# Flamingo block on one core: the router's steps moved inside the attention, and the tail reordered

## The chip, the core and the metric

One Trainium2 chip; the kernel uses one NeuronCore of it. The metric is device time in microseconds (us). The engines have short names in the text and in the profile: PE (TensorE, matrix products and transposes; PEld is its weight load), ACT (ScalarE), DVE (VectorE), POOL (GpSimd), SP (SyncE, which issues most DMAs). Each engine works through its own queue in order; engines wait for each other on semaphores.

## The reference, cut to what matters

```
x = x + tanh(g) * mlstm(layernorm(x), ctx)
x = x + tanh(g) * bitnet_ffn(layernorm(x))
x = x + tanh(g) * attention(layernorm(x), ctx)      # 16 heads of 64
# mixture of experts, top 2 of 8
xn = layernorm(x)
logits = einsum('bsd,de->bse', xn, gate_w)
top_logits, top_idx = top_k(logits, 2)
top_w = softmax(top_logits)
h = silu(einsum('bsd,edf->ebsf', xn, w1)); y = einsum('ebsf,efd->ebsd', h, w2)
x = x + tanh(g) * sum over the two experts of top_w * y
```

x is 8 batches of 512 tokens with 256 features, in float32. The change concerns the third line and the part of the fourth that is done while the attention runs.

## The kernel before

The program is a row of phases, each a block in which all five engines start and end together: load, mLSTM, BitNet, attention, router, experts, combine. The change lies in the attention phase (`attention_phase`) and the router phase (`router_phase`).

**The attention** runs 8 batches b of 8 steps p (a step is a pair of heads), s = 8b + p. The order of every engine's instructions is written out by hand in one `body(b, w)` per engine. In a step PE does, for four tiles m of 128 queries: `scores(s, p, m)` (4 products into PSUM banks), later `turn(n, m)` (8 transposes of the probabilities), `weigh_v` for the step before, `output` (the product with w_0, in two halves), and `project_q` for the next step. Behind the scores comes a chain of engines: DVE `row_max`, ACT `exponents`, DVE `invert` (the reciprocal of the sums), POOL `divide`, PE `turn`, then `copy_turned` (ACT for one head, DVE for the other). The queries are split into a high and a low part, ACT `q_high` and DVE `q_low`; POOL makes the same of the keys with `k_high` and `k_low`.

**The bank jp.** One PSUM bank, `jp` (at_proj in the trace), takes the result of `project_q` in every step, and is read by `q_high` and then `q_low`; after `q_low` it is free until the next step's `project_q`. In that time the same bank is borrowed for other work: `turn_xn` (transposes of the next batch's normalized x, two sets of four, read by ACT `xn_high` and DVE `xn_low`), and the router's `turn_rows` (two sets, read by ACT `copy_rows_T`), `make_logits` (read by DVE `take_logits`) and `ranks` (read by DVE `places`). Every borrower waits for `q_lo`, and the next `project_q` for the borrower's reader.

**The router's work** on a finished batch r is spread over the steps of the following batches. DVE has it in the class `Routing`: `statistics`, `aggregate`, `normalize` (writes rt.rows), `take_logits`, `best_two`, `count`, `places`, `slots` (the row numbers to send to). POOL has it in `Sending`: `inverse_deviation`, `renumber`, then `first` (four indirect DMAs, the scatters of 128 rows each into expert_in), `shift` (changes the rows' numbers) and `second` (four more scatters). Before the change batch b does for r = b - 1: statistics in p1, aggregate in p2, normalize in p3, both sets of turn_rows in p4, make_logits in p7; and for r = b - 2: best_two in p0, count and ranks in p1, slots in p2, scatters two a step in p3, p4, p6 and p7 and shift in p5. The next batch's own normalization has token_stats in p4, normalize in p5 and both sets of turn_xn in p6.

**The router phase** finishes what is left for the last two batches, r = 6 and r = 7. SP loads the experts' weights (w1, w2), then writes padding rows into expert_in: first one block, then, once DVE has set `pads_ready`, one for each of the 8 experts. ACT rounds w1 to its high part, DVE makes the low part with `weights_lo` and then computes the table of blocks. The experts phase starts when all engines are done.

The lines that the prediction names in the trace: L1510 and L1511 scores, L1519 turn, L1496 project_q, L1553 turn_rows, L1490 turn_xn, L1561 make_logits, L1568 and L1569 ranks, L1532 weigh_v, L1542 output; L1753 row_max, L1747 invert, L1760 DVE's and L1682 ACT's copy_turned, L1740 q_low, L1735 xn_low, L1768 add_out; L2016 row.normalize, L2022 take_logits, L1997 statistics; L1878 divide, L1892 k_low, L2111 scatter, L2101 shift and renumber; L2255 weights_lo; L2175 and L2177 the loads of w1 and w2, L2183 the padding rows, L2353 the experts' first loads.

## Time and profile before

| what | value |
|---|---|
| median of 3 runs | 1922.37 us (1921.46 to 1925.57) |
| profiled execution, its own time | 1920.85 us |
| span of that execution, first to last instruction | 1919.0 us |
| PE busy | 1637.5 us, 85% |
| DVE busy | 1260.0 us, 66% |
| ACT busy | 951.2 us, 50% |
| POOL busy | 911.1 us, 47% |
| mean granted clock of PE | 0.933 |

The attention runs from about 551 to 1545 us of the span, the router phase from 1545.5 to about 1592.7, the experts from there. Busy time counts instructions that compute; an engine that stands in a wait is idle. The clock is given as a share of full speed. Times in the timeline are from the span's start.

### The profile page before, as it was taken

Reading aid. Unit: us, or ns where it says so; the run is one execution under the profiler, and the core shown is the slowest. Engines: PE = TensorE matmul, PEld = TensorE weight load, DVE = VectorE, ACT = ScalarE, POOL = GpSimd, SP = SyncE. Lnnn points to the kernel's source line nnn. Section 1 sums busy time; section 2 is a strip of 40 time slices with the busy share of each in tenths; the row PEclk is TensorE's granted clock in tenths of the full one; section 3 lists DMA queues with packets and bytes.
Section 4 is the critical chain, followed back from the end, with each engine's and each line's share of the span. In section 5 each row is a group of like instructions: output and inputs, shape, how many; then the busy total and the mean of one; then the engine's idle time right before and its main releaser. Section 6 shows DMA issues by size and latency. Waiting matters only on the chain. (4 is left out here: it accounts for less than half of the span.)

```text
span 1919.0 us, 33533 instructions
## 1 busy us (share of the span) xinstructions
PE 1637.5 (85%) x10234; PEld 1304.9 (68%) x10251; DVE 1260.0 (66%) x2844; ACT 951.2 (50%) x2068; POOL 911.1 (47%) x1048
## 2 busy tenths in 40 slices
PE   5576639999969999999999999999999927999990
PEld 3366627777757777777777777777777725888880
DVE  5556846767657787777787877778778753434435
ACT  2244336666556666666666566666566621222220
POOL 2023254343346665566676666666666632222220
PEclk9787769999989999999999999999999967999995
DMA  6255124444342222222222122222221062222218
GB/s 233 85 128 105 50 99 152 163 148 169 140 160 81 58 72 72 72 84 61 75 83 86 54 92 80 78 67 77 83 81 61 29 214 82 69 71 68 69 60 265
DMA packets 115904, 190.83 MB, mean 99 GB/s; under 512 B 13312, under 2 KB 57472, under 8 KB 113472
## 3 DMA queue, kind: packets, MB, share of 16 engines
q1 hardware_dynamic: 104496, 167.29, 28.0%
q0 software_dynamic: 6480, 17.74, 2.5%
q10 hardware_dynamic: 4800, 4.20, 0.7%
q8 instruction: 68, 1.11, 0.3%
q14 instruction: 60, 0.49, 0.1%
HBM read 130.22 MB, written 58.89 MB: 99 GB/s over the span
## 5 line engine op out<-in xcount | busy, mean ns | idle before, releaser
L1878 POOL TENSOR_SCALAR xnT<-xnT,at_inverse_sums 128x512 f32<-128x512 f32 x512 | 349.0, 697 | 330.5 <-DVE at_inverse_sums L1747 323.6
L1519 PE MATMUL at_turned<-ident,xnT 128*128 128x128 f32 x2048 | 271.5, 275 | 10.3 <-POOL xnT L1878 10.0
L1519 PEld LDWEIGHTS at_turned<-ident,xnT 128*128 128x128 f32 x2048 | 241.6, 142 | 51.2 <-POOL xnT L1878 16.9
L1674 ACT ACTIVATE xnT<-at_scores_b,at_neg_max 128x512 f32<-128x512 f32 x256 | 176.7, 690 | 182.5 <-DVE at_neg_max L1753 180.8
L1753 DVE TENSOR_REDUCE at_neg_max<-at_scores_b 128x1 f32<-128x512 f32 x256 | 174.7, 682 | 44.0 <-PE at_scores_b L1511 43.1
L1674 ACT ACTIVATE xnT<-at_scores_a,at_neg_max 128x512 f32<-128x512 f32 x256 | 175.4, 685 | 0.5
L1753 DVE TENSOR_REDUCE at_neg_max<-at_scores_a 128x1 f32<-128x512 f32 x256 | 174.1, 680 | 1.0 <-PE at_scores_a L1511 1.0
L2379 POOL DMA_INDIRECT expert_result<-ex_y,ex_result_numbers x71 | 68.2, 961 | 217.1 <-DVE ex_result_numbers L2485 161.4
L1892 POOL TENSOR_TENSOR at_k_lo_twice<-at_k_raw,at_k_hi_twice 128x512 fp32r<-128x512 f32 x128 | 161.5, 1287 | 2.0 <-POOL rt_rows L2101 1.3
L2460 ACT ACTIVATE ex_hidden<-ex_h_psum 128x512 f32<-128x512 f32 x71 | 42.4, 597 | 206.6 <-PE ex_h_psum L2410 206.6
L1510 PE MATMUL at_scores_b<-at_k_hi_twice,at_q_stack 128*128 128x512 f32 x256 | 137.4, 537 | 2.7 <-DVE at_q_stack L1740 2.7
L2426 PE MATMUL ex_y_psum<-route_w,ex_hidden_T 128*128 x568 | 134.5, 380 | 0.9 <-DVE ex_hidden_T L2475 0.9
L1760 DVE COPY at_probs_T<-at_turned 128x512 f32<-128x512 f32 x128 | 87.1, 680 | 72.9 <-PE at_turned L1519 72.9
L1542 PE MATMUL at_out<-at_w,at_o_T 128*128 128x256 f32 x512 | 131.9, 380 | 1.5 <-DVE x_res L1768 0.8
L1760 DVE COPY xnT<-at_turned 128x512 f32<-128x512 f32 x128 | 87.1, 681 | 69.1 <-PE at_turned L1519 69.1
L1532 PE MATMUL at_out<-at_probs_T,at_v 128*64 128x256 f32 x1024 | 117.6, 382 | 1.1 <-DVE x_res L1768 1.1
L1532 PE MATMUL at_out<-xnT,at_v 128*64 128x256 f32 x1024 | 117.6, 382 | 0.0
L1682 ACT ACTIVATE at_probs_T<-at_turned 128x512 f32<-128x512 f32 x128 | 76.5, 597 | 69.8 <-PE at_turned L1519 69.7
L2426 PEld LDWEIGHTS ex_y_psum<-route_w,ex_hidden_T 128*128 128x128 f32 x568 | 102.4, 190 | 12.2 <-issue 1.1
L1682 ACT ACTIVATE xnT<-at_turned 128x512 f32<-128x512 f32 x128 | 76.4, 597 | 66.7 <-PE at_turned L1519 65.9
L1768 DVE SCALAR_TENSOR_TENSOR x_res<-at_out,tanh_gates,x_res 128x512 f32<-128x512 f32 x128 | 95.2, 744 | 16.2 <-PE at_out L1542 14.7
L2470 DVE TENSOR_TENSOR ex_rows_T_lo<-ex_rows_turned,ex_rows_T_hi 128x256 fp32r<-128x256 f32 x71 | 30.1, 424 | 113.5 <-ACT ex_rows_T_hi L2453 113.5
(304 smaller groups left out, 3793.7 us busy)
## 6 DMA issues: line engine op xcount, KB each, us to landing
at_k_raw<-k_rows SPq DMA_DIRECT2D x256, 128.0 KB
v_rows<-bn_v_out SPq DMA_DIRECT2D x32, 512.0 KB, 2.8
k_rows<-bn_k_out SPq DMA_DIRECT2D x32, 512.0 KB, 2.9
at_w_q<-wq_halves SPq DMA_DIRECT2D x64, 256.0 KB, 2.9
at_v<-v_rows SPq DMA_DIRECT2D x16, 1024.0 KB, 4.8
ex_rows<-expert_in SPq DMA_DIRECT2D x72, 128.5 KB, 2.1
gate_raw_weights<-M_rows SPq DMA_DIRECT2D x16, 512.0 KB, 6.5
x_res<-in_x SPq DMA_DIRECT2D x8, 512.0 KB, 5.0
```

Source lines behind the costliest of these rows:

```text
L1510: pe.matmul(bank[:], qs[:, u, hd, q], kh[:, u, hd, :], start=True, stop=False)
L1519: last = pe.transpose(tp[hd][:, j, :], pr[:, m, hd, j * P:(j + 1) * P], k.ident[:])
L1532: last = pe.matmul(op[HALVES[hd], g * 2 * P:(g + 1) * 2 * P], v[:, p // GP_, j, at:at + HD], pT[p % 2][:, g, hd, j, :], start=(j == 0), st ...
L1542: last = pe.matmul(op[:, t * D:(t + 1) * D], oT[:, (2 * g + t) * P:(2 * g + t + 1) * P], w0[:, p, :], start=True, stop=True)
L1674: act.activation(pr[:, m, hd, :], bank[:], ACT.Exp, bias=nmax[:, m, hd:hd + 1], accum_out=sums[:, m, hd:hd + 1]).then_inc(exped, 1)
L1682: act.activation(pT[u][:, m // 2, 0, :, at], tp[0][:], ACT.Copy).then_inc(a_copied, 1)
L1753: dve.tensor_reduce(nmax[:, m, hd:hd + 1], bank[:], AX.X, ALU.max, negate=True).then_inc(maxed, 1)
L1760: dve.tensor_copy(pT[u][:, m // 2, 1, :, at], tp[1][:]).then_inc(b_copied, 1)
L1768: dve.scalar_tensor_tensor(out=xs, in0=op[:].rearrange("p (t e) -> p t e", t=2), scalar=k.tg[:, 2:3], in1=xs, op0=ALU.mult, op1=ALU.add).t ...
L1878: pool.tensor_scalar(pr[:, m, hd, :], pr[:, m, hd, :], rinv[:, m, hd:hd + 1], 1.0, ALU.mult, ALU.mult).then_inc(normed, 1)
L1892: last = pool.tensor_tensor(kl[:, u, hd, :], kr[:, u, hd, :], kh[:, u, hd, :].bitcast(F32), ALU.subtract)
L2426: last = pe.matmul(yp[u][:], hT[:, u, f, :], ro.w2[:, bass.ds(e, 1), f, :], start=(f == 0), stop=(f == FC - 1))
```

## The change

No instruction of the arithmetic is added or taken away; parts are moved to other steps, `best_two` is cut in two (`best_two` and `masks`), and batch 6's routing moves from the router phase into the attention's last batch and its end. After the change, batch b does for r = b - 1: statistics and aggregate in p1, normalize in p2, turn_rows in p2 and p3 (one set each), make_logits in p4, best_two at the end of p5, masks in p6, count at the end of p6, ranks in p7; for r = b - 2: slots in p0, scatters one a place in p0 to p2, shift in p3, scatters in p3 to p5. The next batch has token_stats in p3 and one set of turn_xn in each of p5 and p6. All borrowers of jp stand behind `turn(n + 1, 1)`, the second transposes after weigh_v. The diff, cut to its core:

```diff
                 def turn_rows(r, w, c, s):
                     if c == 0:
                         pe.wait_ge(rt.normed, r + 1)
-                        pe.wait_ge(q_lo, s + 2)
-                    else:
-                        pe.wait_ge(rt.copied, DC * r + 1)
+                    pe.wait_ge(q_lo, s + 2)
...
                         if new:
                             pe.wait_ge(q_lo, s + 1)
-                            if p + 1 == PAIRS:
-                                pe.wait_ge(xn_lo, DC * (b + 2))
                             if p == 0 and r2:
-                                pe.wait_ge(rt.step, RS * (b - 2) + 1)
-                            if p == 2 and r2:
                                 pe.wait_ge(rt.step, RS * (b - 2) + 12)
+                            if p in (3, 4) and r1:
+                                pe.wait_ge(rt.copied, DC * (b - 1) + p - 2)
                             if p == 5 and r1:
-                                pe.wait_ge(rt.copied, DC * b)
+                                pe.wait_ge(rt.step, RS * (b - 1) + 1)
+                            if p in (6, 7) and not last:
+                                pe.wait_ge(xn_lo, DC * (b + 1) + p - 5)
...
-                        if p == 1 and r2:
-                            ranks(b - 2, s)
+                        scores(s, p, 3)
+                        turn(n + 1, 1)
+                        if p in (2, 3) and r1:
+                            turn_rows(b - 1, 1 - w, p - 2, s)
                         if p == 4 and r1:
-                            turn_rows(b - 1, 1 - w, 0, s)
-                        if p == 6 and not last:
-                            pe.wait_ge(q_lo, s + 2)
-                            turn_xn(b + 1, 0, jp[:])
-                        if p == 7 and r1 and not last:
...
                             make_logits(b - 1, s)
-
-                        scores(s, p, 3)
-                        turn(n + 1, 1)
-                        if p == 4 and r1:
-                            turn_rows(b - 1, 1 - w, 1, s)
-                        if p == 6 and not last:
-                            pe.wait_ge(xn_lo, DC * (b + 1) + 1)
-                            turn_xn(b + 1, 1, jp[:])
+                        if p in (5, 6) and not last:
+                            pe.wait_ge(q_lo, s + 2)
+                            turn_xn(b + 1, p - 5, jp[:])
+                        if p == 7 and r1:
+                            ranks(b - 1, min(s, NSTEP - 2))
...
                         exponents(n + 3, 3)
                         copy_turned(n + 1, 1, u, s)
-                        if p == 4 and r1:
-                            copy_rows_T(b - 1, 1)
-                        if p == 6 and not last:
-                            xn_high(b + 1, 1, 1 - w, jp[:])
+                        if p in (2, 3) and r1:
+                            copy_rows_T(b - 1, p - 2)
+                        if p in (5, 6) and not last:
+                            xn_high(b + 1, p - 5, 1 - w, jp[:])
...
                         if old:
                             add_out(b if p >= 1 else b - 1, s - 1, 0)
+                        if p == 1 and r1:
+                            row.aggregate(b - 1)
+                        if p == 3 and not last:
+                            mean_and_var(b + 1)
+                        if p == 5 and r1:
+                            row.best_two(b - 1)
+                        if p == 6 and r1:
+                            row.count(b - 1)
...
                     copy_turned(NP - 1, 3, s % 2, s)
+                    row.slots(B - 2)
                     add_out(B - 1, s - 1, 1)
...
-                        if p == 3 and r1:
+                        divide(n, 0)
+                        if p == 2 and r1:
                             send.inverse_deviation(b - 1)
                             send.renumber(b - 1)
...
+                        if p == 1 and r2:
+                            send.first(b - 2, (1,))
+                        if p == 3 and r2:
                             send.shift(b - 2)
-                        if r2 and p in (6, 7):
-                            send.second(b - 2, (2 * (p - 6), 2 * (p - 6) + 1))
+                        if p in (4, 5) and r2:
+                            send.second(b - 2, (2 * p - 7,))
                         if not (last and p == PAIRS - 1):
                             k_low(s + 1, 1 - u)
                         divide(n + 1, 1)
+                        if p in (0, 1, 2) and r2:
+                            send.first(b - 2, ((0, 2, 3)[p],))
+                        if p in (3, 4) and r2:
+                            send.second(b - 2, (2 * p - 6,))
...
+                def after():
+                    divide(NP - 1, 3)
+                    send.first(B - 2, range(NT))
+                    send.shift(B - 2)
+                    send.second(B - 2, range(NT))
```

In the router phase everything for batch 6 (L - 1) goes, ACT copies the turned rows before it waits for w1, and `weights_lo(range(NE))` moves from before the table of blocks to behind its last reciprocal.

How it moves the instructions is seen at three places. The first is PE, in step p4 of batch 3 before the change, from the product with v on (at_proj is the bank jp, rt_rows the router's rows):

```order
L1532 MATMUL at_out<-at_probs_T,at_v 64x256 x15
L1553 MATMUL at_proj<-ident,rt_rows 128x128 [waits at_q_lo,rt_normed]
L1553 MATMUL at_proj<-ident,rt_rows 128x128 x3
L1510 MATMUL at_scores_b<-at_k_hi_twice,at_q_stack 128x512 [waits at_exped]
L1511 MATMUL at_scores_b<-at_k_lo_twice,at_q_stack 128x512
L1510 MATMUL at_scores_a<-at_k_hi_twice,at_q_stack 128x512 [waits at_exped]
L1511 MATMUL at_scores_a<-at_k_lo_twice,at_q_stack 128x512
L1519 MATMUL at_turned<-ident,xnT 128x128 [waits at_b_copied,at_normed]
```

And after the change, in step p2 of a batch, from the same product on to the next projection:

```order
L1532 MATMUL at_out<-at_probs_T,at_v 64x256 x15
L1510 MATMUL at_scores_b<-at_k_hi_twice,at_q_stack 128x512 [waits at_exped]
L1511 MATMUL at_scores_b<-at_k_lo_twice,at_q_stack 128x512
...
L1519 MATMUL at_turned<-ident,xnT 128x128 [waits at_a_copied,at_normed]
L1519 MATMUL at_turned<-ident,xnT 128x128 x3
L1551 MATMUL at_proj<-ident,rt_rows 128x128 [waits at_q_lo,rt_normed]
L1551 MATMUL at_proj<-ident,rt_rows 128x128 x3
L1542 MATMUL at_out<-at_w,at_o_T 128x256 [waits at_o_copied]
...
L1496 MATMUL at_proj<-at_xn_hi,at_w_q 128x512 [waits at_wq_in,rt_copied,at_q_lo]
```

The first set of row transposes has moved from ahead of the fourth score products to behind the transposes that follow them, and the next projection now waits for their copy.

The second place is POOL around the router's inverse deviation: before the change, in p3,

```order
L2097 TENSOR_TENSOR rt_rstd<-rt_var_eps,neg_half 128x4 [waits rt_var_step]
L2101 TENSOR_SCALAR rt_rows<-rt_rows 128x4 [waits rt_second_out]
L1878 TENSOR_SCALAR xnT<-xnT,at_inverse_sums 128x512 [waits rt_numbered,at_inverted]
L1878 TENSOR_SCALAR xnT<-xnT,at_inverse_sums 128x512
L2111 DMA expert_in<-rt_rows,rt_in_row 33920x257 [waits rt_normed,rt_rows_ready]
L2111 DMA expert_in<-rt_rows,rt_in_row 33920x257
L1892 TENSOR_TENSOR at_k_lo_twice<-at_k_raw,at_k_hi_twice 128x512 [waits at_k_hi]
```

and after it, in p2:

```order
L2100 TENSOR_TENSOR rt_rstd<-rt_var_eps,neg_half 128x4 [waits rt_var_step]
L2105 TENSOR_SCALAR rt_rows<-rt_rows 128x4 [waits rt_second_out]
L1880 TENSOR_TENSOR at_k_lo_twice<-at_k_raw,at_k_hi_twice 128x512 [waits rt_numbered,at_k_hi]
L1880 TENSOR_TENSOR at_k_lo_twice<-at_k_raw,at_k_hi_twice 128x512
L1866 TENSOR_SCALAR xnT<-xnT,at_inverse_sums 128x512 [waits at_inverted]
L1866 TENSOR_SCALAR xnT<-xnT,at_inverse_sums 128x512
L2115 DMA expert_in<-rt_rows,rt_in_row 33920x257
```

No scatter stands ahead of k_low any more in the step that normalizes the rows; the deviation and the renumbering do, behind the division.

The third place is DVE after the change, from the end of p5 into p6:

```order
L1723 TENSOR_TENSOR at_xn_lo<-at_proj,at_xn_hi 128x512 [waits at_xn_hi]
L1756 SCALAR_TENSOR_TENSOR x_res<-at_out,tanh_gates,x_res 128x512 [waits at_x_added,at_w0_done]
L2027 MAX rt_top<-rt_logits 128x8 [waits rt_step]
L2027 MAX rt_top<-rt_logits 128x8 x3
L2030 MAX_INDEX rt_index<-rt_top,rt_logits 128x8 [waits rt_step]
L2030 MAX_INDEX rt_index<-rt_top,rt_logits 128x8 x3
L1741 TENSOR_REDUCE at_neg_max<-at_scores_b 128x1 [waits at_scored]
```

xn_low and the search for the two best logits now stand between the step's last transposes and the first row maximum of the next step.

## Rows read from the trace of the kernel before

**Rows 1.** Busy time by stretch: batch 1; batches 2 to 6; steps 0-6 of batch 7.

```profile
core 0: us, PE busy (x) PEld busy (x) DVE busy (x) ACT busy (x) POOL busy (x), PEclk, DMA share, GB/s
...
661.84:783.96 122.12, 118.53 (x786) 94.31 (x785) 91.90 (x189) 78.25 (x189) 73.63 (x91) 0.99 0.23 70
783.96:1415.10 631.14, 594.10 (x3933) 470.00 (x3931) 486.75 (x1076) 390.93 (x941) 412.06 (x500) 0.99 0.24 76
1415.10:1519.57 104.47, 100.43 (x671) 79.18 (x669) 82.54 (x181) 67.54 (x164) 70.40 (x87) 1.00 0.21 64
```

**Rows 2.** Busy time by stretch: steps p1 to p4, p6 and p7 of batch 6.

```profile
1302.72:1319.18 16.46, 14.21 (x99) 11.25 (x97) 13.47 (x31) 10.46 (x26) 9.09 (x12) 1.00 0.25 87
1319.18:1333.30 14.12, 14.12 (x97) 11.20 (x95) 11.25 (x30) 9.06 (x23) 8.85 (x11) 1.00 0.19 57
1333.30:1349.51 16.21, 14.57 (x97) 11.10 (x95) 13.74 (x24) 8.94 (x24) 12.30 (x15) 1.00 0.21 66
1349.51:1368.31 18.80, 16.61 (x105) 13.37 (x103) 13.80 (x32) 12.45 (x30) 12.42 (x16) 0.91 0.34 113
...
1382.45:1397.55 15.10, 15.04 (x105) 12.03 (x103) 11.42 (x24) 10.40 (x27) 11.04 (x13) 1.00 0.23 70
1397.55:1415.09 17.54, 16.19 (x113) 12.91 (x111) 11.38 (x22) 10.23 (x25) 11.11 (x14) 1.00 0.20 61
```

**Rows 3.** Timeline of PE in batch 6: start, length, instruction, idle time before.

```profile
1316.57 0.18 PE L1568 MATMUL at_proj<-rt_both_masks,rt_earlier_partitions 128*128 128x32 bf16 x1 [2.25 <-DVE at_q_stack L1740]
...
1347.66 1.33 PE L1519 MATMUL at_turned<-ident,xnT 128*128 128x128 f32 x8 [1.62 <-POOL xnT L1878]
...
1363.31 0.77 PE L1553 MATMUL at_proj<-ident,rt_rows 128*128 128x128 f32 x4 [2.19 <-DVE at_q_stack L1740]
...
1400.01 1.17 PE L1496 MATMUL at_proj<-at_xn_hi,at_w_q 128*128 128x512 f32 x4 [1.18 <-issue]
...
1410.74 1.92 PE L1561 MATMUL at_proj<-rt_gate_w,rt_rows_T 128*128 128x8 f32 x16 [0.16 <-DVE at_q_stack L1740]
...
1412.52 0.48 PE L1510 MATMUL at_scores_b<-at_k_hi_twice,at_q_stack 128*128 128x512 f32 x1
```

**Rows 4.** Timeline of DVE and POOL in step p3 of batch 6.

```profile
1342.76 3.87 DVE L2016 TENSOR_SCALAR rt_rows<-x_res,rt_mean_var,rt_rstd 128x256 f32<-128x256 f32 x4
1342.99 2.51 POOL L1892 TENSOR_TENSOR at_k_lo_twice<-at_k_raw,at_k_hi_twice 128x512 fp32r<-128x512 f32 x2
```

**Rows 5.** Timeline: end of a plain step (batch 7, p5), and xn_low of batch 6.

```profile
1399.22 0.69 DVE L1735 TENSOR_TENSOR at_xn_lo<-at_proj,at_xn_hi 128x512 fp32r<-128x512 f32 x1 [1.23 <-ACT at_xn_hi L1654]
...
1503.61 0.69 DVE L1753 TENSOR_REDUCE at_neg_max<-at_scores_b 128x1 f32<-128x512 f32 x1 [0.70 <-PE at_scores_b L1511]
...
1505.67 0.60 ACT L1682 ACTIVATE at_probs_T<-at_turned 128x512 f32<-128x512 f32 x1
...
1506.54 0.63 PE L1496 MATMUL at_proj<-at_xn_hi,at_w_q 128*128 128x512 f32 x2
```

**Rows 6.** Timeline of DVE, end of the attention and router phase.

```profile
1535.46 0.69 DVE L1760 COPY at_probs_T<-at_turned 128x512 f32<-128x512 f32 x1 [1.28 <-PE at_turned L1519]
...
1545.53 1.41 DVE L1997 BATCH_NORM_STATS2 rt_stats<-x_res 128x6 f32<-128x256 f32 x4 [0.32 <-PEq L1434]
...
1566.25 0.19 DVE L2022 COPY rt_logits<-ro_logits_psum 128x32 f32<-128x32 f32 x1 [12.17 <-PE ro_logits_psum L2210]
...
1570.56 9.16 DVE L2255 TENSOR_TENSOR route_w_lo<-route_w_lo,route_w_hi 128x1024 fp32r<-128x1024 f32 x8
```

**Rows 7.** Timeline of POOL in the router phase: scatters, and the shift behind them.

```profile
1558.32 0.96 POOL L2111 DMA_INDIRECT expert_in<-rt_rows,rt_in_row  x1 [0.31 <-issue]
...
1577.46 1.96 POOL L2111 DMA_INDIRECT expert_in<-rt_rows,rt_in_row  x1 [0.31 <-issue]
1581.05 0.20 POOL L2101 TENSOR_SCALAR rt_rows<-rt_rows 128x4 f32<-128x4 f32 x1 [1.63 <-DMA expert_in<-rt_rows,rt_in_row]
```

**Rows 8.** Timeline of SP's DMA queue in the router phase.

```profile
1549.89 15.71 SPq L2177 DMA_DIRECT2D route_w<-in_w  x8
...
1581.20 8.45 SPq L2183 DMA_DIRECT2D expert_in<-ro_padding_rows  x8
1592.67 2.60 SPq L2353 DMA_DIRECT2D ex_rows<-expert_in  x3
```

More of the change, by code:

```diff
@@ L1824, in body @@
                         if p == 0 and r2:
-                            row.best_two(b - 2)
-                        if p == 1:
-                            if r2:
-                                row.count(b - 2)
-                            if r1:
-                                row.statistics(b - 1)
-                        if p == 2:
-                            if r1:
-                                row.aggregate(b - 1)
-                            if r2:
-                                row.slots(b - 2)
-                        if p == 3 and r1:
+                            row.slots(b - 2)
+                        if p == 1 and r1:
+                            row.statistics(b - 1)
+                        if p == 2 and r1:
                             row.normalize(b - 1)
-                        if p == 4 and not last:
+                        if p == 3 and not last:
                             token_stats(b + 1, range(NT))
-                            mean_and_var(b + 1)
                         if p == 5 and not last:
                             normalize(b + 1, range(NT))
+                        if p == 6 and r1:
+                            row.masks(b - 1)
                         invert(n + 1, 1)
@@ L1846, in body @@
                             q_low(s + 1, 1 - u)
-                        if p == 6 and not last:
-                            xn_low(b + 1, 0, 1 - w, jp[:])
                         row_max(n + 3, 3)
@@ L1915, in body @@
                             send.constants(p - 2)
[L1916 removed]
+                        divide(n, 0)
+                        if p == 2 and r1:
                             send.inverse_deviation(b - 1)
                             send.renumber(b - 1)
[L1919 to L1924 removed]
+                        if p == 1 and r2:
+                            send.first(b - 2, (1,))
+                        if p == 3 and r2:
                             send.shift(b - 2)
[L1926 to L1927 removed]
+                        if p in (4, 5) and r2:
+                            send.second(b - 2, (2 * p - 7,))
                         if not (last and p == PAIRS - 1):
@@ L1930, in body @@
                         divide(n + 1, 1)
+                        if p in (0, 1, 2) and r2:
+                            send.first(b - 2, ((0, 2, 3)[p],))
+                        if p in (3, 4) and r2:
+                            send.second(b - 2, (2 * p - 6,))
+                        if p == 4 and not last:
+                            inverse_deviation(b + 1)
                         divide(n + 2, 2)
@@ L1933, in body @@
                             k_high(s + 2, u)
-                batches(pool, before, body, lambda: divide(NP - 1, 3))
+                def after():
[3 more added lines that the diff above has]
+                    send.second(B - 2, range(NT))
+                batches(pool, before, body, after)
 class RouterState:
@@ L2031, in best_two, with masks @@
             last = dve.max_index(rt.idx[:, t, :], rt.top[:, t, :], rt.lg[:, t, :])
-        self.did(last, n + 3)
+        last.then_inc(rt.step, 1)
+    def masks(self, r):
+        dve, rt, n = self.dve, self.rt, RS * r
+        dve.wait_ge(rt.step, n + 3)
         dve.tensor_tensor(rt.ex[:, 0, NT * r:NT * (r + 1)], rt.top[:, :, 1], rt.top[:, :, 0],
@@ L2195, in _ @@
                 pool.memset(zrow[:, 0:D], 0.0).then_inc(blank, 1)
-                send.first(L - 1, range(NT))
-                send.shift(L - 1)
-                send.second(L - 1, range(NT))
                 send.first(L, range(NT))
@@ L2248, in _ @@
             def _(dve):
-                row = Routing(dve, k, rt, None)
-                row.statistics(L)
-                row.aggregate(L)
                 def weights_lo(es):
@@ L2256, in weights_lo @@
                                           ALU.subtract).then_inc(ro.w1_low, 1)
-                row.take_logits(L - 1, lp[(L - 1) % 2][:])
-                row.best_two(L - 1)
+                row = Routing(dve, k, rt, None)
+                row.statistics(L)
+                row.aggregate(L)
                 row.normalize(L)
-                row.count(L - 1)
-                row.places(L - 1, rp[(L - 1) % 2][:])
-                row.slots(L - 1)
                 row.take_logits(L, lp[L % 2][:])
                 row.best_two(L)
+                row.masks(L)
                 row.count(L)
@@ L2268, in _ @@
                 row.slots(L)
-                weights_lo(range(NE))
                 fstep = Steps(dve, f_step)
@@ L2306, in _ @@
                 fstep(dve.reciprocal(ex[:, 1, :], ex[:, 1, :]))
+                weights_lo(range(NE))
                 fstep(dve.tensor_scalar(ro.weight[:, 0, :], ex[:, 1, :], k.tg[:, 3:4], None, ALU.mult))
```

41 lines of the change are left out of this document (16 added, 25 removed).

## The prediction

> **What bounds the kernel now.** The page's busy times come first: of the engines TensorE (PE) has by far the most, so the question is where it stands still. The table by stretches then cuts the attention at PE's first score product of a step (scores(s, p, 0)). Five batches, 2 to 6, take 631.14 us, 126.2 each; batch 1 takes 122.12, and the seven whole steps of batch 7 take 104.47 [rows 1]. Inside batch 6, step 2 holds nothing of the router on PE and lasts 14.12 us, with PE busy in all of it: that is the floor of a step, and PE sets it [rows 2]. Eight floors are 113.0, so 13.5 us of a batch are extra. By step, against 14.12: p1 2.3, p3 2.1, p4 4.7, p6 1.0, p7 3.4 [rows 2].
>
> The timeline of PE says what they are [rows 3]. In p1 the ranks stand behind weigh_v and wait 2.25 us for VectorE's (DVE) q_low, which frees the bank jp. In p4 the first set of row transposes does the same for 2.19 us; the clock then falls (0.91 over the step, [rows 2]), which costs 16.61 - 14.12 - 0.92 = 1.6 us of busy time beside the eight transposes. In p3 PE waits 1.62 us for GpSimd's (POOL) division, late because DVE was in row.normalize. In p7 the projection waits 1.18 us for xn_low. Real work is small: eight transposes are 15.04 - 14.12 = 0.92 us (p6 against p2), so 0.46 a set of four, and the logits 1412.52 - 1410.74 = 1.78 us to the next product [rows 2, 3]. Four sets, logits and ranks are 3.7 us; the other 9.8 of the 13.5 are waits and clock.
>
> **Part one: the bank users, and their waits.** They now come after turn(n + 1, 1), where q_low has long ended, so the 2.2 us waits of p1 and p4 go, and with them the clock's fall, as a fall is seen only around these. What is late next is the projection of the following step, which needs jp back: ScalarE's (ACT) copy, and for xn also DVE's subtraction. In a plain step ACT begins its last copy_turned 0.87 us before the projection starts (1505.67, 1506.54) [rows 5]; it takes about 0.5 until the next ACT instruction, then 0.6 for the bank's copy and, for xn, 0.7 on DVE [rows 5]. The set of transposes pushes the projection back by 0.46. So rows copied cost 0.5 + 0.6 + 0.1 - 0.87 - 0.46, nothing, and xn costs about 0.6, both plus whatever ACT and DVE are late. DVE has 0.7 us of slack before row_max(3) [rows 5]; inserts of 1.3 to 1.4 (normalize, statistics) make the chain 0.6 late, masks of 0.8 only 0.1. I get: p2 to p3 (normalize) 0.5, p3 to p4 (token_stats) 0.55, p5 to p6 (normalize xn) 1.2, p6 to p7 (masks) 0.7. The old wait of this kind was 1.18, in the same region, and the clock stayed at 1.00 [rows 2, 3].
>
> **Part two: normalize against k_low.** In p3 row.normalize took 3.87 us for four instructions. It started at 1342.76, k_low ran from 1342.99 to 1345.50 [rows 4], and the rest went fast: DVE was held until POOL was through. What made k_low so late were two scatters ahead of it. Now both stand in p2: inverse_deviation and renumber (about 1.5 us together) come after divide(n, 0) and before k_low, and no scatter. But aggregate at the end of p1 makes DVE's row_max, and so POOL's divisions, some 1.2 us late. I put the end of k_low 1.0 us behind the start of normalize, which costs 0.8 us: 0.3 at turn(n + 1, 1) and 0.5 more at the projection of p3. Ends: 0 (k_low done earlier) and the old 2.1 [rows 2]; 0.8 lies between since the scatters, 2.2 us, are gone. In batches 1 and 2 renumber does nothing: 0.35. The Trainium skill, SBUF — State Buffer, on the two sides of SBUF, calls the pair of ports that DVE and GpSimd share an exclusive lock, held by whichever instruction started first, for that instruction. Here DVE's start is recorded first and it still waited for both instructions of k_low; by the rule it would wait for one at most, and the cost here would be nearer 0.3 than 0.8, or 3 us less in all.
>
> **The other moves.** Scatters are one a place (1.26 us with their gap, [rows 7]). The one before k_low in p1, p4, p5 replaces two; one behind divide(n + 1, 1) falls into the time in which POOL waits for DVE's next reciprocal. In p4 a scatter and inverse_deviation, some 2.4 us, should just fit there. I cost them at 0; without the cover, 1.3 us a step. best_two (1.0 us) and count (0.75) stand behind add_out at the ends of p5 and p6, behind the late xn_low: they start row_max(0) nearly 3 us late. PE's own wait for the projection covers 0.7 to 1.2 of that, and its four score products and the transposes before turn(n - 1, 3) the rest; I take 0.1, against 1 where they did not. statistics in p1 and slots in p0: 0.1 each; statistics stood there before, and slots is half of best_two.
>
> Sum for batches 3 to 6: p0 0.1, p1 0.1, p2 0.46 + 0.3, p3 1.0 + 0.46, p4 0.55 + 1.85, p5 0.46, p6 1.3 + 0.46, p7 0.7 + 0.05: 7.8. Batch 2 has 7.2. Before, the five had 631.14 - 565.2 = 65.9 us extra, now 38.4: **-27.5**. Batch 1: 122.12 - 113.0 = 9.1 before, 7.1 now, **-2**. Batch 7: 104.47 - 98.9 = 5.6 before; now no xn, so 0.2 + 1.8 + 0.4 + 1.8 = 4.2: **-1.4**. Batch 0 has only xn, and two waits instead of one: **+0.5**. Attention: **-30.4**.
>
> **The tail.** Batch 6's remaining routing leaves the router phase. slots goes behind DVE's last copy_turned (1535.46 to 1536.1) [rows 6]: 0.9 us more before weigh_v. Then POOL sends eight scatters at the end of attention: from 1537.3, four at 1.26, 1.6 until they have landed (1.63 in [rows 7]), 0.5 for shift, four more: 1549.3. All engines leave the phase together, at 1545.5 now [rows 6], so the router phase starts **3.9 us later**.
>
> Inside it, from its start T: rows of SP say what ends it now: the eight pad writes start at T + 35.7, take 8.45 us to issue, and the experts' first load goes at 1592.67, T + 47.2 [rows 8]. They waited for DVE, which did the 9.16 us of weights_lo first [rows 6]. Now: statistics, deviation, normalize to T + 4.7, transposes and ACT's copy (no longer behind w1's load) to T + 7.4, logits at the low clock to T + 11.1, and from there to the slots as now, 1570.56 - 1566.25 = 4.3: T + 15.5. Pads are ready at T + 16.2, but SP has issued w2 and the first pad row only at T + 21.5 (20.2 plus 1.36) [rows 8]; + 8.45 and 2.8 to land: T + 32.8. DVE ends the table at T + 25, weights_lo at T + 34. POOL: first scatters T + 16 to 21, landing behind w2's transfer at about T + 26, then four during weights_lo, where one takes 1.96 instead of 0.96 (2.26 with its gap, [rows 7]): T + 35.5, + 1.6 = T + 37. So the phase is 10 us shorter, and the tail **-6.2**. Bounds: -9 (DVE ends it), -2 (scatters land late).
>
> Total 1920.85 - 30.4 - 6.2 = 1884.3 against the profiled execution; the median of the runs lies 1.5 above it, so **about 1885 us**.
>
> **Rivals.**
> 1. *The chain to the projection is covered*, with no more than real work left: my waits in attention are about 24 us, so 1861; half of them, 1873. For: DVE has idle time in each step [rows 5], in which delays shrink. Against: in p7 such a wait was there [rows 3]. 0.15.
> 2. *The hold of [rows 4] moves to p2 in full*, if POOL starts k_low behind the start of normalize: 2.1 + 0.46 + 0.95 instead of 1.76 in p2 and p3, 1.7 us in six batches: 1895. Against: it needs POOL 1.5 us later than I have it. 0.12.
> 3. *The tail gives nothing*: POOL's eight scatters hold the phase, and w2's transfer holds the rest. 1891. 0.08.
> 4. *Slower.* Each of the 28 projections behind a bank user (two in batches 0 and 7, four in the others) waits as long as the row transposes of p4 did, 2.19 us, and the clock falls each time as it did there. Against my mean of 0.9 that is 1.3 + 1.6 = 2.9 us, 81 in all: 1966; half the sites would give 1925. It decides where those waits get that long; with 1.18 in the same place p7 kept 1.00 [rows 2, 3]. 0.04.
> 5. *It does nothing*: the bank's users were only a symptom and other waits fill in. Within 0.2%. 0.02.
>
> The forecast itself has 0.59. The range goes from half of rival 1 with a good tail, 1869, to rival 2 with rival 3, 1901. This kernel's measurement tells 0.2% (4 us) from no change. Faster 0.94, same 0.02, slower 0.04.
>
> **What would show it.** PE should have no gap before ranks or the first row transposes, no stretch of attention below clock 0.97; steps p0 and p1 near 14.2, p4 near 16.5, p5 near 14.6; gaps before the projection of 0.5 to 1.3 us at the starts of p3, p4, p6, p7. row.normalize should take 1.4 to 2.4 us instead of 3.87. The router phase should start at about 1545.5 - 30.4 + 3.9 = 1519 us and last 37. Wrong would be: a batch above 123 us, a clock below 1.00 in several steps, normalize still near 3.9, or a router phase of 42 us and more.

## The result and the profile after

The changed kernel takes **1894.05 us** (median of 4 runs, 1892.97 to 1895.85) against 1923.97 for the kernel before on the same chip (4 runs, 1921.46 to 1927.76): a ratio of 0.9844, 95% interval 0.9824 to 0.9864. Faster, as forecast, and inside the range, but by 30 us where 37 were forecast. The profiled execution took 1893.9 us, with a span of 1892.1; by the profiles the change is 1893.9 - 1920.85 = -27.0.

The table by stretches of the changed kernel, with the columns of [rows 1]: batch 1, batches 2 to 6, the seven whole steps of batch 7; then p1 to p7 of batch 6, which answer to [rows 2].

```profile
663.20:784.10 120.90, 118.22 (x789) 92.85 (x787) 97.02 (x211) 77.89 (x189) 73.80 (x91) 1.00 0.23 71
784.10:1389.60 605.50, 592.01 (x3932) 463.68 (x3931) 488.77 (x1076) 388.50 (x941) 414.78 (x500) 1.00 0.26 79
1389.60:1493.00 103.40, 102.66 (x685) 80.76 (x683) 81.34 (x177) 67.29 (x164) 72.84 (x89) 1.00 0.22 67
...
1282.58:1296.71 14.13, 14.13 (x97) 11.20 (x95) 11.28 (x23) 8.87 (x22) 11.01 (x13) 1.00 0.38 129
1296.71:1312.07 15.36, 15.32 (x101) 11.41 (x99) 14.32 (x30) 9.51 (x24) 11.36 (x14) 1.00 0.20 61
1312.07:1327.60 15.53, 14.82 (x101) 11.55 (x99) 12.12 (x27) 10.36 (x27) 10.30 (x13) 1.00 0.22 67
1327.60:1344.14 16.54, 16.16 (x112) 12.90 (x111) 12.60 (x27) 10.96 (x27) 14.08 (x17) 1.00 0.37 119
1344.14:1358.70 14.56, 14.56 (x100) 11.64 (x99) 11.43 (x24) 8.47 (x21) 8.22 (x10) 1.00 0.24 77
1358.70:1374.61 15.91, 14.82 (x100) 11.55 (x99) 13.21 (x39) 10.49 (x27) 9.44 (x12) 1.00 0.18 50
1374.61:1389.62 15.01, 14.52 (x99) 11.25 (x97) 11.71 (x25) 9.65 (x23) 8.68 (x12) 1.00 0.17 52
```

Batches 2 to 6 fell from 631.14 to 605.50, 121.1 each, with PE busy in 592.01 of it. Every step of batches 1 to 7 has a clock of 1.00; before, five of those steps had 0.91. The extra over the floor of 14.12 us a step is now spread out: 1.2 in p2, 1.4 in p3, 2.4 in p4, 0.4 in p5, 1.8 in p6, 0.9 in p7, together 8.2 us a batch.

PE's timeline of batch 6 shows what took the place of [rows 3]: two groups of transposes in p2, then the projections at the starts of p3, p4, p6 and p7, with a set of row transposes and one of turn_xn.

```profile
1301.89 1.30 PE L1519 MATMUL at_turned<-ident,xnT 128*128 128x128 f32 x8
...
1309.74 1.32 PE L1519 MATMUL at_turned<-ident,xnT 128*128 128x128 f32 x8
1310.92 0.63 PE L1551 MATMUL at_proj<-ident,rt_rows 128*128 128x128 f32 x4
...
1314.06 1.18 PE L1496 MATMUL at_proj<-at_xn_hi,at_w_q 128*128 128x512 f32 x4 [0.71 <-issue]
...
1329.24 1.17 PE L1496 MATMUL at_proj<-at_xn_hi,at_w_q 128*128 128x512 f32 x4 [0.38 <-issue]
...
1361.06 1.17 PE L1496 MATMUL at_proj<-at_xn_hi,at_w_q 128*128 128x512 f32 x4 [1.09 <-issue]
...
1373.50 0.60 PE L1490 MATMUL at_proj<-ident,at_xn 128*128 128x128 f32 x4
...
1376.39 0.94 PE L1496 MATMUL at_proj<-at_xn_hi,at_w_q 128*128 128x512 f32 x3 [0.49 <-issue]
```

The transposes of the borrowed bank have no bracket: they wait for nothing. The waits of 2.25, 1.62 and 2.19 us are gone; four of 0.38 to 1.09 stand instead. In p2 some waiting is hidden in two groups of eight transposes, which take 1.30 and 1.32 us where the others of that step take 1.03.

Now DVE and POOL around row.normalize in p2 of batch 6 (answers to [rows 4]); the rows x1 are single instructions of it and of k_low.

```profile
1306.22 2.48 DVE L2015 TENSOR_SCALAR rt_rows<-x_res,rt_mean_var,rt_rstd 128x256 f32<-128x256 f32 x4
...
1306.68 1.37 DVE L2015 TENSOR_SCALAR rt_rows<-x_res,rt_mean_var,rt_rstd 128x256 f32<-128x256 f32 x1
...
1305.33 1.28 POOL L1880 TENSOR_TENSOR at_k_lo_twice<-at_k_raw,at_k_hi_twice 128x512 fp32r<-128x512 f32 x1 [0.21 <-POOL rt_rows L2105]
...
1306.57 1.33 POOL L1880 TENSOR_TENSOR at_k_lo_twice<-at_k_raw,at_k_hi_twice 128x512 fp32r<-128x512 f32 x1
```

Four instructions of normalize take 2.48 us instead of 3.87. The first got in at the end of k_low's first; the second waited for k_low's second alone (until 1307.90) and took 1.37.

The tail is where the forecast fails. The table has, in this order, DVE's last add_out and first statistics, POOL's first and last scatter of batch 6, its shift and last scatter in the router phase, and SP's first loads, pads and the experts' first load; they answer to [rows 6], [rows 7] and [rows 8].

```profile
1519.29 0.75 DVE L1756 SCALAR_TENSOR_TENSOR x_res<-at_out,tanh_gates,x_res 128x512 f32<-128x512 f32 x1 [1.22 <-PE at_out L1542]
1528.04 1.41 DVE L1996 BATCH_NORM_STATS2 rt_stats<-x_res 128x6 f32<-128x256 f32 x4 [8.00 <-PEq L1434]
...
1511.27 1.08 POOL L2115 DMA_INDIRECT expert_in<-rt_rows,rt_in_row  x1 [1.89 <-DVE rt_in_row L2070]
...
1522.14 0.96 POOL L2115 DMA_INDIRECT expert_in<-rt_rows,rt_in_row  x1 [0.30 <-issue]
...
1554.48 0.20 POOL L2105 TENSOR_SCALAR rt_rows<-rt_rows 128x4 f32<-128x4 f32 x1 [5.31 <-DMA expert_in<-rt_rows,rt_in_row]
...
1561.45 0.98 POOL L2115 DMA_INDIRECT expert_in<-rt_rows,rt_in_row  x1 [0.30 <-issue]
...
1527.99 4.38 SPq L2179 DMA_DIRECT2D route_w_lo<-in_w  x8
...
1549.70 8.11 SPq L2187 DMA_DIRECT2D expert_in<-ro_padding_rows  x8
1565.92 5.12 SPq L2347 DMA_DIRECT2D ex_rows<-expert_in  x5
```

DVE stands still for 8.00 us before the router phase. POOL's last scatter ended at 1523.10, yet the phase starts at 1527.99, **4.9 us later**. The phase then lasts 1565.92 - 1527.99 = 37.9 us (47.2 before). From the start of step 63 (1493.0; 1519.57 before) to the phase it is 35.0 us, where it was 25.9. So the tail lost 9.1 us ahead of the phase and won 9.3 in it: next to nothing.

| part | before | after | difference | forecast |
|---|---|---|---|---|
| up to the attention's first scores | 550.8 | 552.1 | +1.3 | 0 |
| attention to the start of step 63 | 968.8 | 940.9 | -27.9 | -30.4 |
| step 63 to the router phase | 25.9 | 35.0 | +9.1 | +3.9 |
| router phase | 47.2 | 37.9 | -9.3 | -10 |
| experts and the rest | 326.3 | 326.2 | -0.1 | 0 |

What the phase waited for has an entry of its own in POOL's queue: a DRAIN at the end of each block. (DVE's ends 0.05 us behind DVE's last instruction, both before and after the change.) The rows are that entry at the end of the attention after the change, at the same place before it, and at the end of BitNet before it; they give count, shortest, median and longest in nanoseconds, and first and last start.

```profile
L1434 POOLq DRAIN  x1: 9708/9708/9708, 1518.0 to 1518.0; - x1
...
L1434 POOLq DRAIN  x1: 5382/5382/5382, 1533.7 to 1533.7; - x1
...
L879 POOLq DRAIN  x1: 1148/1148/1148, 530.3 to 530.3; - x1
```

After the change it ends at 1527.8, 4.7 us behind the last scatter and 0.2 us before the phase starts. Before the change it ended 4.0 us behind the last division (1535.1 to 1539.1), which nothing waited for, as DVE worked until 1545.2. At the end of BitNet it ended 0.1 us behind POOL's last instruction (530.34 + 1.05 = 531.39).

### The profile page after: what moved, and what is told of

Same layout as the page of the kernel before. It is cut to its first block and busy times, and to the rows that moved or that the text cites. A ratio compares the mean times of both kernels' runs of the same rounds, so it can differ in the third digit from the quotient of the medians.

```text
span 1892.1 us, 33552 instructions
## 1 busy us (share of the span) xinstructions
PE 1643.0 (87%) x10250; PEld 1300.2 (69%) x10251; DVE 1266.1 (67%) x2844; ACT 948.3 (50%) x2068; POOL 914.9 (48%) x1048
## 5 line engine op out<-in xcount | busy, mean ns | idle before, releaser
L1519 PEld LDWEIGHTS at_turned<-ident,xnT 128*128 128x128 f32 x2048 | 237.4, 140 | 43.5 <-POOL xnT L1866 11.7
L2464 DVE TENSOR_TENSOR ex_rows_T_lo<-ex_rows_turned,ex_rows_T_hi 128x256 fp32r<-128x256 f32 x71 | 30.1, 424 | 113.2 <-ACT ex_rows_T_hi L2447 113.2
```

The source lines that it names most:

```text
L1519: last = pe.transpose(tp[hd][:, j, :], pr[:, m, hd, j * P:(j + 1) * P], k.ident[:])
```

## The experiments

Each ran beside the kernel before on its own chip; those medians (of 7 runs) were 1922.94 us (first four), 1921.41 (next three) and 1926.32 (last two). "One run" means no interval.

**1. Ranks alone** (the kernel before, with ranks moved behind the second transposes of p1).

```diff
-                        if p == 1 and r2:
-                            ranks(b - 2, s)
...
                         turn(n + 1, 1)
+                        if p == 1 and r2:
+                            ranks(b - 2, s)
```

> The kernel before, with the ranks alone moved behind the second transposes of p1. Theory (the wait of 2.25 us there was for q_low, and behind the transposes it has passed): step p1 of batches 2 to 7 falls from 16.5 to about 14.2 us, and the one fall of the clock in p1 goes; 6 x 2.3 + 1.6 = 15 us less, about 1906. Rival (PE was only waiting there for DVE's chain, which it then meets later in the step or in p2): p1 stays near 16, or p2 grows by the same, and the whole is within 3 us of before.

1909.89 us, one run. The stretches p1, p2 and p4 of batch 6:

```profile
1294.57:1309.25 14.68, 14.67 (x99) 11.20 (x97) 12.64 (x29) 9.58 (x24) 8.96 (x11) 1.00 0.29 101
1309.25:1323.70 14.45, 14.38 (x96) 11.11 (x95) 12.02 (x32) 9.85 (x25) 8.94 (x11) 1.00 0.21 56
1339.90:1358.72 18.82, 16.63 (x104) 13.45 (x103) 13.82 (x32) 12.62 (x30) 12.78 (x16) 0.91 0.35 113
```

That is 13 us less, where 15 were expected. Of the 2.3 us of p1, 1.8 went; 0.5 stayed in p1 and 0.3 came back in p2. Batches without a fall of the clock show it cleanly: 125.02 before (batch 3), 123.56 here (batch 4), 1.5 less. The fall in p1 is gone; the code of p4 is untouched, and falls stay there, in batches 1, 3 and 6.

**2. Row transposes alone** (the kernel before, one set in p4 and one in p5, both behind the second transposes).

```diff
-                        if p == 4 and r1:
-                            turn_rows(b - 1, 1 - w, 0, s)
...
                         turn(n + 1, 1)
-                        if p == 4 and r1:
-                            turn_rows(b - 1, 1 - w, 1, s)
+                        if p in (4, 5) and r1:
+                            turn_rows(b - 1, 1 - w, p - 4, s)
```

> The kernel before, with the two sets of row transposes alone moved behind the second transposes, one in p4 and one in p5; the copies and the next projections' waits go with them, and all else stays. Theory: p4 loses its wait of 2.2 us and the fall of the clock; left are 0.46 us a set and a wait before the projections of p5 and p6 of about 0.5 each, so p4, p5 and the start of p6 together have some 2 us over the floor instead of 3.1 to 4.7; about 13 us less over the batches 1 to 6, nothing in 7. Rival: the projections' waits reach 2 us each and PE's clock falls there, no gain.

1923.09 us, one run: no gain, a miss. The stretches are p7 of batch 3 and p1, p4, p5 of batch 6; below them are PE's projection and logits in that p7, and the clock of p7 up to the fall and in it.

```profile
1016.90:1036.00 19.10, 17.75 (x113) 14.22 (x112) 11.91 (x24) 11.27 (x29) 12.46 (x16) 0.93 0.19 57
...
1301.80:1319.93 18.13, 15.87 (x98) 12.60 (x97) 14.00 (x32) 11.44 (x28) 10.63 (x14) 0.91 0.23 79
1350.28:1365.25 14.97, 14.96 (x101) 11.52 (x99) 12.88 (x30) 9.93 (x24) 11.02 (x13) 1.00 0.38 118
1365.25:1380.77 15.52, 14.80 (x100) 11.55 (x99) 12.12 (x27) 10.36 (x27) 10.21 (x13) 1.00 0.24 76
```

```profile
1019.54 1.17 PE L1496 MATMUL at_proj<-at_xn_hi,at_w_q 128*128 128x512 f32 x4 [1.19 <-issue]
...
1030.29 1.92 PE L1559 MATMUL at_proj<-rt_gate_w,rt_rows_T 128*128 128x8 f32 x16 [0.17 <-DVE at_q_stack L1734]
...
1016.90:1033.19 16.29, 14.94 (x103) 11.69 (x102) 10.14 (x20) 9.32 (x24) 10.96 (x13) 1.00 0.22 66
1033.19:1036.60 3.41, 3.41 (x14) 3.03 (x13) 1.76 (x5) 1.95 (x5) 2.10 (x3) 0.50 0.00 0
```

Two things cancel the gain. p4 lost 2.2 us of wait, but p5 and p6 became 1.4 and 0.6 longer, by the set itself and by projections that wait for ACT's copies: batch 5, with no fall, takes 124.93 against 125.02. And the falls did not go: they moved to p7 of batches 1 to 4 and p1 of batches 6 and 7. In that p7 PE waits 1.19 us, as it did before the change at a clock of 1.00 [rows 2, 3]; but the fall begins 13.7 us behind that wait and 1.0 us behind the 16 short products of the logits. Before the change the fall in batch 6 began at 1363.65, 0.3 us behind the end of the 2.19 us wait.

**3. The tail split** (the changed kernel with shift and the second four scatters of batch 6 in the router phase).

```diff
                     send.first(B - 2, range(NT))
-                    send.shift(B - 2)
-                    send.second(B - 2, range(NT))
...
+                send.shift(L - 1)
+                send.second(L - 1, range(NT))
                 send.first(L, range(NT))
```

> The changed kernel, with shift and the second four scatters of batch 6 sent at the start of the router phase instead of the end of the attention. Theory (POOL leaves a phase some 4.7 us after its last instruction, and the phase's end waits for that): POOL's last scatter ends at about 1516.2, the router phase starts at about 1521 instead of 1528, DVE's and PE's end now deciding; the moved scatters fit POOL's idle 11 us there, so 7 us less, about 1887. Rival (the end waits for the DMAs on the way, or the scatters among the weight loads delay what follows): the phase is longer by what it starts earlier, 1893 to 1895.

1889.15 us (4 runs), ratio 0.9822 (0.9799 to 0.9845). That interval overlaps the changed kernel's, so the gain is read from the stretches. The rows are the last scatter of POOL and the start of the phase on DVE.

```profile
1515.55 0.96 POOL L2113 DMA_INDIRECT expert_in<-rt_rows,rt_in_row  x1 [0.30 <-issue]
...
1519.67 0.75 DVE L1756 SCALAR_TENSOR_TENSOR x_res<-at_out,tanh_gates,x_res 128x512 f32<-128x512 f32 x1 [1.22 <-PE at_out L1542]
1521.12 1.41 DVE L1994 BATCH_NORM_STATS2 rt_stats<-x_res 128x6 f32<-128x256 f32 x4 [0.70 <-PEq L1434]
```

From step 63 to the phase it is now 27.7 us instead of 35.0: POOL's last scatter ends 6.6 us earlier and 4.6 us before the phase starts; DVE ends 0.7 us before it. POOL's DRAIN is still the last to end, at 1520.8, 0.4 us behind DVE's; in this run, as before the change, after it and in experiment 8, the phase starts 0.2 us behind the last DRAIN. The four scatters moved into the router phase cost 1.5 us there (39.4 against 37.9). These two give 5.8 us. The profiled run lost 2 again in the experts phase (328.2 against 326.2), whose code is the same and which takes 325.7 to 328.2 us in the profiles of this case.

**4. weights_lo ahead of the table again** (the changed kernel).

```diff
                 row.slots(L)
+                weights_lo(range(NE))
...
                 fstep(dve.reciprocal(ex[:, 1, :], ex[:, 1, :]))
-                weights_lo(range(NE))
```

> The changed kernel, with weights_lo back ahead of the table of blocks. Theory (POOL's scatters ended the changed router phase, and they are slow while weights_lo runs): the pads are ready 9 us later, the first four scatters of batch 7 are slow and the last four quick; the phase stays 36 to 38.5 us, within 1.5 us of the 37.9 of the change, so this move brought nothing. Rival (the move of weights_lo is what shortened the phase): 9 us longer, about 47, 1903.

1892.6 us, one run; the router phase takes 38.6 us, against 37.9 to 38.1 in the four profiles that have it as changed. So that move, which looks like the main one of the tail, is worth 0.5 to 0.7 us; the rest of the 9.3 is left to batch 6's work leaving the phase and to ACT's copy, no longer behind w1's load; no run parts these two.

**5. Normalize behind q_low** (the changed kernel, p2).

```diff
-                        if p == 2 and r1:
-                            row.normalize(b - 1)
                         invert(n + 1, 1)
...
                             q_low(s + 1, 1 - u)
+                        if p == 2 and r1:
+                            row.normalize(b - 1)
                         row_max(n + 3, 3)
```

> The changed kernel, with row.normalize of p2 behind q_low instead of ahead of the second reciprocal. Theory (DVE is held while POOL runs k_low, 1.1 us of the 2.48 that normalize takes, and by then k_low is over): normalize takes 1.4 us, the wait before the projection of p3 falls from 0.96 to about 0.5 and the transposes of p2 wait no more for the division; about 1 us a batch in batches 1 to 7, 6 us less, about 1888. Rival (the place, not the hold: normalize now stands between the last score products and their row maxima): the wait before p3's projection stays 0.96 or grows, no gain.

1893.82 us, one run; batches 3 to 6 at 120.92 against 121.16, 0.24 less, not the 1 us expected. DVE's normalize and POOL's work beside it in batch 6:

```profile
1307.48 1.91 DVE L2015 TENSOR_SCALAR rt_rows<-x_res,rt_mean_var,rt_rstd 128x256 f32<-128x256 f32 x4
...
1304.17 2.51 POOL L1880 TENSOR_TENSOR at_k_lo_twice<-at_k_raw,at_k_hi_twice 128x512 fp32r<-128x512 f32 x2 [0.21 <-POOL rt_rows L2105]
1306.65 1.36 POOL L1866 TENSOR_SCALAR xnT<-xnT,at_inverse_sums 128x512 f32<-128x512 f32 x2
1308.18 1.12 POOL L2115 DMA_INDIRECT expert_in<-rt_rows,rt_in_row  x1 [0.17 <-issue]
```

Free of k_low, normalize meets POOL's next division and still takes 1.91 us (1.47 alone in the router phase), and it now delays row_max(3). The new place returns a quarter of a microsecond a batch: the wait for k_low is gone, and one for the division and a delay of row_max(3) have come. What a normalize that is held by nothing would give, no run here shows.

**6. ACT's bank copy before its last copy_turned** (the changed kernel, p2, p3, p5, p6).

```diff
                         exponents(n + 3, 3)
-                        copy_turned(n + 1, 1, u, s)
                         if p in (2, 3) and r1:
                             copy_rows_T(b - 1, p - 2)
                         if p in (5, 6) and not last:
                             xn_high(b + 1, p - 5, 1 - w, jp[:])
+                        copy_turned(n + 1, 1, u, s)
```

> The changed kernel, with ACT's copy of the borrowed bank ahead of its last copy_turned of the step instead of behind it, in all four steps. Theory (the projection behind a borrower waits for ACT's order: 0.5 us of each wait is copy_turned): the waits at the starts of p3, p4, p6 and p7, now 0.95, 0.6, 1.3 and 0.7, each lose about 0.5; 26 places, 12 us less, about 1882. Rival (copy_turned late by 0.5 holds the next transposes or weigh_v): the gain returns at the transposes behind the projection, within 2 us of 1894.

1881.15 us (4 runs), ratio 0.9789 (0.9773 to 0.9806). The attention up to step 63 takes 927.8 us against 940.9. Batches 3 to 6 take 119.19, 1.97 less: 0.49 at each of the four projections. In p6 of batch 6 PE's wait is 0.61 where it was 1.09, and in p7 it is gone:

```profile
1346.92 1.17 PE L1496 MATMUL at_proj<-at_xn_hi,at_w_q 128*128 128x512 f32 x4 [0.61 <-issue]
...
1361.75 1.18 PE L1496 MATMUL at_proj<-at_xn_hi,at_w_q 128*128 128x512 f32 x4
```

This shows the prediction's chain (last copy_turned, then the bank's copy, then DVE) as the cause of the waits: one place in ACT's order moves all four.

**7. Experiments 3, 5 and 6 together.**

> The changed kernel with the three edits together: the split tail, normalize behind q_low, ACT's bank copy first. Theory: they act at different places and add up, 7 + 5 + 12 us less, about 1870 to 1872. Rival (the same waits are counted twice, as normalize and the bank's copy both act on the projection of p3): 1 to 3 us less than the sum.

**1872.52 us** (4 runs, 1871.27 to 1873.2), ratio 0.9743 (0.9727 to 0.9759): faster than both kernels. Batches 3 to 6 take 118.98, which is 2.2 less where experiments 5 and 6 gave 0.24 and 1.97; 27.7 us lie between step 63 and the phase, 39.3 in it. By the stretches, the parts add up.

**8. One more instruction of POOL, no DMA** (the kernel before).

```diff
+                def after():
+                    divide(NP - 1, 3)
+                    pool.wait_ge(w0_done, 2 * NSTEP)
+                    pool.memset(veps[:], 0.0)
```

> The kernel before with one more instruction on POOL at the attention's end: it waits for PE's last output product (about 1544 of the span) and sets 16 bytes a partition to zero, with no DMA. Theory (POOL leaves a phase 4 to 5 us after its last compute, whatever it was): the router phase's first DVE instruction moves from 1545.5 to 1548.3 or later, some 4.0 to 4.9 us behind the small instruction, and the whole is 3 us longer. Rival (in the changed kernel it was the scatters' descriptors or landing that POOL waited for): without a DMA the phase starts within 0.6 us of DVE's last instruction, at 1545.5 to 1546, and the time does not change.

1929.88 us, one run. The rows are POOL's last instruction, DVE's last of the attention, and the first of the router phase.

```profile
1548.81 0.10 POOL L1938 MEMSET at_var_eps<- 128x4 f32 x1 [9.41 <-PE at_out L1542]
...
1548.79 0.75 DVE L1768 SCALAR_TENSOR_TENSOR x_res<-at_out,tanh_gates,x_res 128x512 f32<-128x512 f32 x1 [1.23 <-PE at_out L1542]
1553.20 1.41 DVE L2002 BATCH_NORM_STATS2 rt_stats<-x_res 128x6 f32<-128x256 f32 x4 [3.66 <-PEq L1434]
```

0.1 us of work that ends before DVE does (1548.91 against 1549.54) makes DVE wait 3.66 us where it waited 0.32; from step 63 to the phase it is 29.3 instead of 25.9. The phase starts 4.3 us behind the memset, and POOL's last scatter had landed 15 us earlier (1533.9). So the gap is not the landing of the last scatters; with scatters last it was 4.6 and 4.9. It is no fixed cost of POOL's leaving a block either: at the ends of mLSTM and BitNet, where POOL has sent no DMA, its DRAIN ends 0.1 us behind its last instruction. Every block with scatters in it has a longer one. That the earlier scatters are the cause is a guess: no run here sends none in the attention.

**9. Both sets of turn_xn in p6** (the changed kernel, as before the change).

```diff
+                        if p == 6 and not last:
+                            pe.wait_ge(q_lo, s + 2)
+                            turn_xn(b + 1, 0, jp[:])
                         scores(s, p, 3)
                         turn(n + 1, 1)
...
-                        if p in (5, 6) and not last:
-                            pe.wait_ge(q_lo, s + 2)
-                            turn_xn(b + 1, p - 5, jp[:])
+                        if p == 6 and not last:
+                            pe.wait_ge(xn_lo, DC * (b + 1) + 1)
+                            turn_xn(b + 1, 1, jp[:])
```

> The changed kernel with both sets of turn_xn in p6 again, as before the change (the first behind weigh_v, the second behind the second transposes), and one wait of the projection, in p7, instead of two. Theory A (a set alone in a step costs the next projection a wait, so that spreading the two sets cost time): p5 and p6 lose some 0.46 + 1.3 and win 0.46, p7 waits 1.2 instead of 0.7: 0.6 to 0.8 us less in each of seven batches, 1889 to 1890 us, clock 1.00. Rival B (the place behind weigh_v waits for q_low, late by masks in p6, and the clock falls there or nearby): the step p6 takes 16 us and more, some steps lie at a clock of 0.91, the batches are at 121 to 123 and the time at 1894 to 1905.

1897.94 us (4 runs), ratio 0.9845 (0.9827 to 0.9862), the changed kernel's own ratio. The rows are PE's first set in p6 and its projection in p7 of batch 6.

```profile
1373.58 0.66 PE L1490 MATMUL at_proj<-ident,at_xn 128*128 128x128 f32 x4 [0.78 <-DVE at_q_stack L1733]
...
1379.48 1.17 PE L1496 MATMUL at_proj<-at_xn_hi,at_w_q 128*128 128x512 f32 x4 [1.20 <-issue]
```

Neither theory as written: batches 3 to 6 take 121.35 (121.16 with the sets spread), the clock stays at 1.00. In batch 0, where no masks stand in p6, steps p5 to p7 take 44.8 us against 45.3 spread, the gain of theory A. In the others masks stand ahead of q_low on DVE (0.8 us), the set behind weigh_v waits 0.78, and the gain is gone. For xn, then, spreading cost 0.5 us in batch 0 and brought 0.2 in each of the others. The run moves a set to another step and to another place in it at once, so it doesn't tell which of the two does this.

## Why the prediction was right in sign and 9 us short

- **The bank users' waits** (right). The 2.25, 1.62 and 2.19 us waits are gone, and four smaller ones came at the projections named, 0.71, 0.38, 1.09 and 0.49 against a forecast of 1.0 (0.5 for the bank and 0.5 for the hold of part two), 0.55, 1.2 and 0.7. Experiment 6 confirms their chain by its 0.49 each.
- **The sum of the attention** (a little off): 8.2 extra a batch, forecast 7.8; batches 2 to 6 gave 25.6 instead of 27.5, batch 1 gave 1.2 instead of 2, batch 7 1.1 instead of 1.4, batch 0 +0.1 instead of +0.5 (its steps p5 to p7 did grow by 0.5, but its first two, at a low clock in both runs, took 0.3 less). In all -27.9 for -30.4. (The forecast's last line is rounded down: 1884.3 and 1.5 make 1885.8.)
- **The clock** (right in effect, its reason too narrow). Five falls of 1.6 us (18.80 against 17.20 for p4) are gone, 8 of the 27.9 us. But the prediction tied them to the long waits of p1 and p4 and called 1.18 us safe; experiment 2 has four falls in steps whose longest wait is 1.19, though they begin right behind the logits and not behind that wait. What keeps a clock of 1.00 in the changed kernel no run here isolates.
- **Normalize against k_low** (near). 2.48 us in batch 6, just above the forecast 1.4 to 2.4. k_low ended 1.7 us behind its start, not 1.0, and p2 and p3 cost 1.2 + 1.4, where the terms said 0.8 + 1.5. In p2 the term for waiting was 0.3 and 0.8 came: the first slow group of transposes (1.30 us) is ahead of normalize and had no term. The rule of the Trainium skill (SBUF — State Buffer, on the two sides of SBUF: a lock for one instruction) fits the new rows: DVE's second instruction waited for one of POOL's, 1.37 us, and its first got in between the two. It does not fit [rows 4], where DVE waited for both. The saving that the prediction worked out from it, 3 us in all, did not come either. Experiment 5 doesn't settle it, as normalize there meets the division instead.
- **The start of the router phase** (the step that failed). "All engines leave the phase together ... so the router phase starts 3.9 us later" put nothing between POOL's last scatter and the next phase. The scatters' own times were right (last end forecast 29.7 us behind step 63, measured 30.1). The missing term is 4.9 us, and experiments 3 and 8 show it. Before the change it was covered: POOL's DRAIN ended at 1539.1, DVE at 1545.2, so DVE ended that phase. With it the tail gave nothing, which is what rival 3 said (0.08), and by its first reason, POOL holding the phase; its second, w2's transfer holding the rest, did not come true. That 1894 lies by rival 2's 1895 is chance: the hold did not move to p2 in full.
- **The router phase** (right): 37.9 for 37, with the second scatters slowed beside weights_lo as forecast. But the move named for it is worth only 0.7 of the 9.3 (experiment 4). The phase before the change took 47.2 to 49.4 us in the four profiles that have it.
- **The 1.3 us before the attention's first scores**, in code that the change doesn't touch, are run to run: these scores lie between 548.9 and 554.5 in the profiles of this case.

Sum of the misses: 5.2 (start of the phase) + 2.5 (attention) + 1.3 (before it) + 0.7 (router phase) = 9.7, less 0.1 in the experts: the 9.6 by which the profiles miss the forecast of -36.6. What stays open is how the gain of a batch without a fall, 125.02 - 121.14 = 3.9, splits: ranks alone give 1.5, row transposes alone 0.1, and the other 2.3 come only from the rest of the new order (normalize, logits, xn), which no run took apart. By steps, batch 3 took 2.35 us less in p1, 0.7 less in each of p3 and p4 and 2.6 less in p7, where the logits left and the wait for xn shrank; p2, p5 and p6 took 1.2, 0.4 and 0.8 more. In experiment 2 the wait moved on instead of going.

## What to carry to other kernels

A wait for a shared buffer doesn't vanish when its user moves later; it becomes the next user's wait for the reader, so move the reader too: one line in ACT's order (experiment 6) took another 13 us off the attention, where the whole change had taken 28. Before work is put at the end of an engine's part in a phase, look at how long that engine takes from its last instruction to the next phase, and whether another engine covers that today: the DRAIN entries at the end of the block show both.

## What the runs showed of the hardware

- At the attention's end POOL's last instruction lies 4.3 us (a memset), 4.6 and 4.9 us (scatters) before the next phase; for DVE it was 0.3 us in the kernel before. POOL's DRAIN ended 4.0, 4.3 and 4.7 us behind that instruction; at the ends of mLSTM and BitNet, blocks without DMAs of POOL, it ended 0.1 us behind it. In the changed kernel the router phase's last scatter too ends at 1562.43, 3.5 us ahead of the experts' first load.
- PE's clock fell to a mean of 0.91 to 0.93 in single steps (of its levels, 2.4 and 1.2 GHz, it was at the lower one for 3.41 us: 0.50 from 1033.19 to 1036.60 in experiment 2), at p4 or p1 before the change, and at p7 behind the logits once p4 was relieved; the same p7 had kept 1.00 before.
- A scatter takes about 0.96 us alone and 1.68 to 1.97 us while DVE subtracts in weights_lo (1552.3 to 1561.4). Experiment 4, with weights_lo ahead of the table, turns it round: three of the first four scatters take 1.97 to 2.00 us, and the last four 0.96 to 1.21.
